# The nine engine orders of a two-stage transformer kernel, drawn up anew

## The chip, the cores and the metric

The kernel runs on all 8 cores of one Trainium2 chip. Each core takes two of the 16 batches, the cores exchange nothing, and every core runs the same program. The metric is the device time in microseconds of the slowest core. A core has the engines TensorE (PE in the profile, its weight loads PEld), VectorE (DVE), ScalarE (ACT), GpSimd (POOL) and SyncE (SP), which here only issues DMAs. Each engine works off its own list of instructions in order, and waits on semaphores that the others raise.

## The reference

```python
x = L0_attn_x                                   # (16, 512, 128) float32
x = x + 0.5 * ffn0(layernorm(x))                # q, k, v = x@Wq, x@Wk, x@Wv; 16 heads of 8
x = x + attn0(layernorm(x))                     # causal attention of 16 heads, with biases
x = x + 0.5 * ffn0(layernorm(x))
x = x + 0.5 * ffn1(layernorm(x))                # fp4: quantised x and weights, silu(gate) * up, down
x = x + attn1(layernorm(x))                     # linear attention (elu + 1), then an MLP with gelu
x = x + 0.5 * ffn1(layernorm(x))

def ffn0(x):                                    # all 512 x 512 scores of each head
    attn = softmax(einsum('bqd,bkd->bkq', q, k) / sqrt(128))
    z = gelu(l2_normalize(l2_normalize(einsum('bqk,bkv', attn, v) @ Wo) @ Wff))
```

In attn0 a key after the query is hidden; its scores are scaled by 1/sqrt(8).

## The kernel before

The code has two stages. Stage 1 (function `attention_layers`) does the first three lines of the reference: four passes of ffn0, named `f_*` with n = 0 to 3 (n = 0, 1 for batches 0 and 1 ahead of the attention, n = 2, 3 for them after it), and the causal attention `a_*` with n = 0, 1. Stage 2 (`fp4_and_linear_layers`) does the other three.

The program has no scheduler. Nine strings hold the order of the steps of each engine: STAGE1_SP, STAGE1_POOL, STAGE1_ACT, STAGE1_DVE, STAGE1_PE, and STAGE2_POOL, STAGE2_ACT, STAGE2_DVE, STAGE2_PE. A word such as `f_max:1.59-63` stands for the steps f_max of pass 1, tiles 59 to 63, one after the other. Each engine's program runs through its string and calls one small function for each step; what the function waits for is written in it and is the same wherever the step stands. Dependencies are thus kept by semaphores, and the strings say only what goes ahead of what on one engine.

One pass of ffn0 has these steps. f_stats and f_apply (VectorE) normalise the batch, f_xT turns it (TensorE, L989, copied out by ScalarE), f_q, f_k and f_v project it (TensorE L1084 and L995). q and k are split in bf16 parts (ScalarE L623 writes the first, VectorE L803 and L795 the rest, GpSimd L523 the last), SyncE spills the parts to DRAM (f_spill, L439 to L442) and stacks them back in the layout of the score product (f_stack, six or more DMAs each, L461). Then 64 score tiles of 128x512 follow: f_scores on TensorE (L1006), f_max on VectorE (L810), f_exps on ScalarE (L614, with its sum). Every eighth tile f_invert (L817) and GpSimd's values (L535) scale the values, and f_av (L1017) multiplies them. After that wo, zT, ff, the norms, gelu and f_x bring the pass to its end; they run under the next pass's tiles.

The causal attention has, for each batch, 44 a_max (TensorE L1033 with a mask L1035, VectorE L896), 40 a_scores (L1052), 40 a_exps (ScalarE L690), GpSimd's causal cut (L553), 16 a_av (L1068), and uT, a_u, cT, a_wo, a_x for its output. The maxima of a group of heads are turned (mT:n.0 to mT:n.3) and written as rows of the stacked operands by SyncE (rows:n.0 to rows:n.3, L469). a_q, a_k and a_v are its projections (L1118), a_spill and a_stack their way through DRAM. SyncE's a_stack waits for the spills of its batch, and stands in one queue with the rows.

The products of stage 1 share a ring of six PSUM banks, which `ring_banks` hands out in the order in which STAGE1_PE names them; so a step can't start before the one six ring steps earlier has been read.

pad:0.0 and pad:0.1 are ScalarE's clears of the stacked operands (L628, 3.6 us each), minus:0 a small DMA of constant rows, a_weights the turned weights of the attention (TensorE L1159, VectorE L867 to L870), w4 and w4_quantise the fp4 weights of stage 2 (copied at L1303 to L1305).

Stage 2 has two fp4 layers in units of four and two token tiles: silu, h, h_max, h_over, h_inv, h_exponent, h_shift, h_round on the way to hT and down; between them the linear attention: l_stats, l_apply, z_stats, qkv (L2075), features, the products mult1 and mult2 (L1555, L1563, on VectorE or GpSimd), their sums, attT, wo (L2090), x1 (L1938), fc and proj. bias:0 (VectorE, L1892 to L1900) splits the biases, and behind it SyncE sends them to the place where TensorE's qkv reads them (L1589); operands:0 prepares the weights of fc and proj.

## Time and profile before

| what | value |
|---|---|
| device time, three runs | 498.67, 500.26, 498.85 us |
| median | 498.85 us |
| span of the profiled execution, slowest core | 496.1 us |
| median less span | 2.75 us |
| spans of the eight cores | 489.8 to 496.1 us |
| busy: TensorE, VectorE, ScalarE, GpSimd | 370.8, 409.0, 319.0, 170.9 us |
| mean granted clock of TensorE on the core shown | 0.877 |

The profile is of one execution, on the slowest core. Each engine's busy time is the sum of its instructions' durations. The rows below have an idle time in square brackets: how long the engine stood before the instruction, and which instruction released it. A row with "x4" is a group of four instructions of one line that followed each other closely. SPq rows are SyncE's queue issuing DMAs. Stage 1 ends at about 341 us, stage 2 fills the rest.

### The profile page before, as it was taken

To read this page: it belongs to the slowest core of one execution; us is meant where nothing else is said; L and a number is where in the kernel's file an instruction comes from. 1 tells how busy PE (TensorE), PEld (TensorE's weight loads), DVE (VectorE), ACT (ScalarE), POOL (GpSimd) and SP (SyncE) were. 2 spreads that over 40 slices of the span, in tenths; PEclk is the share of its full clock that TensorE was granted. 3 is DMA by queue.
4 is the path that set the end of the run, shared out by engine and by line. 5 is a ranking of instruction groups with operands and counts; after the bars stand their busy time and mean duration, and the time that the engine had idled before them with its cause. 6 is when DMAs were issued, how large, how long until landed. Compare 5 with 4: busy or idle time off the path is not lost. (4 is left out here: it accounts for less than half of the span.)

```text
span 496.1 us, 6939 instructions; the slowest of 8 cores (489.8 to 496.1 us)
## 1 busy us (share of the span) xinstructions
PE 370.8 (75%) x2032; PEld 163.2 (33%) x2032; DVE 409.0 (82%) x954; ACT 319.0 (64%) x808; POOL 170.9 (34%) x256
## 2 busy tenths in 40 slices
PE   3658878597899988899887888835585903698666
PEld 1312213121354444442221222123263502266345
DVE  5998999969988659838989998866998599868892
ACT  4559999879568543789979989943334611545341
POOL 5243001120034411541011020033464796645571
PEclk9888999879999999999989999995858565599895
DMA  4555400024300351045005300000200000000001
GB/s 115 121 162 155 151 1 1 1 54 120 104 3 2 88 147 46 29 96 157 0 1 153 124 1 1 2 0 16 49 2 1 0 0 0 1 2 0 1 1 43
DMA packets 18176, 24.20 MB, mean 49 GB/s; under 512 B 3767, under 2 KB 15418, under 8 KB 17274
## 3 DMA queue, kind: packets, MB, share of 16 engines
q1 hardware_dynamic: 18138, 23.76, 17.0%
q8 instruction: 16, 0.26, 0.2%
q14 instruction: 22, 0.18, 0.1%
HBM read 16.74 MB, written 6.82 MB: 47 GB/s over the span
## 5 line engine op out<-in xcount | busy, mean ns | idle before, releaser
L614 ACT ACTIVATE exps<-ring,f_negmax 128x512 f32<-128x512 f32 x256 | 172.7, 773 | 20.7 <-DVE f_negmax L810 19.4
L810 DVE TENSOR_REDUCE f_negmax<-ring 128x1 f32<-128x512 f32 x256 | 157.0, 676 | 18.3 <-PE ring L1006 18.1
L1006 PE MATMUL ring<-qs,ks 125*128 125x512 bf16 x256 | 85.6, 402 | 30.9 <-ACT exps L614 26.0
L614 ACT ACTIVATION_READ_ACCUMULATOR exps<-ring,f_negmax 128x1 f32 x256 | 74.9, 292 | 0.0
L1017 PE MATMUL f_av<-exps,f_vs 128*32 128x512 f32 x512 | 69.9, 644 | 5.8 <-POOL f_vs L535 5.7
L1006 PEld LDWEIGHTS ring<-qs,ks 125*128 125x128 bf16 x256 | 21.9, 98 | 110.8 <-ACT exps L614 92.6
L535 POOL TENSOR_TENSOR f_vs<-f_v,f_inv 128x64 f32<-128x64 f32 x32 | 9.4, 294 | 137.8 <-DVE f_inv L817 137.8
L896 DVE TENSOR_REDUCE a_mx<-ring 128x1 f32<-128x384 f32 (+3 forms) x88 | 49.9, 629 | 5.9 <-PE ring L1035 5.7
L1033 PE MATMUL ring<-ks,qs 125*128 125x128 bf16 (+3 forms) x128 | 28.3, 301 | 3.2 <-DMA qs<-scratch_q 1.5
L2055 PE MATMUL s_down<-wdT,s_hqT 128*128 128x128 f32 (+1 forms) x96 | 20.1, 374 | 5.4 <-ACT s_hqT L1717 5.4
L1017 PEld LDWEIGHTS f_av<-exps,f_vs 128*32 128x32 f32 x512 | 12.5, 113 | 32.2 <-issue 19.5
L1052 PE MATMUL ring<-qs,ks 128*128 128x512 bf16 (+3 forms) x128 | 22.0, 301 | 0.5 <-DMA qs<-a_mrows 0.3
L1035 PE MATMUL ring<-mask_qk,identb 128*128 128x128 bf16 (+2 forms) x88 | 21.5, 244 | 0.0
L690 ACT ACTIVATE a_expsA<-ring 128x512 f32<-128x512 f32 x32 | 16.8, 598 | 6.5 <-PE ring L1052 6.4
L2055 PEld LDWEIGHTS s_down<-wdT,s_hqT 128*128 128x128 f32 (+1 forms) x96 | 18.1, 278 | 8.0 <-ACT s_hqT L1717 6.5
L2044 PE MATMUL s_hT<-ident,s_hq 128*128 128x128 f32 (+1 forms) x48 | 11.4, 363 | 9.2 <-POOL s_hq L1620 7.9
L1033 PEld LDWEIGHTS ring<-ks,qs 125*128 125x128 bf16 x128 | 10.8, 97 | 20.2 <-DVE a_mx L896 4.2
L523 POOL TENSOR_TENSOR parts_q<-rest_q,parts_q 128x512 bf16<-128x512 f32 x6 | 6.9, 1158 | 30.0 <-DVE parts_q L795 30.0
L690 ACT ACTIVATE a_expsB<-ring 128x512 f32<-128x512 f32 x32 | 16.6, 612 | 1.1 <-PE ring L1052 1.1
L2018 PE MATMUL s_turn_bank<-ident,s_att 128*128 128x128 f32 x8 | 2.2, 396 | 19.3 <-POOL s_att L1649 18.5
L1620 POOL TENSOR_TENSOR s_hq<-s_hy,s_h_scale 128x352 f32<-128x352 f32 x16 | 14.0, 884 | 6.3 <-DVE s_hy L1872 4.6
L1611 POOL TENSOR_TENSOR s_hy<-s_h,s_h_inv 128x352 f32<-128x352 f32 x16 | 13.7, 858 | 6.4 <-DVE s_h_inv L1858 5.8
(250 smaller groups left out, 740.8 us busy)
## 6 DMA issues: line engine op xcount, KB each, us to landing
ks<-scratch_k SPq DMA_DIRECT2D x36, 96.0 KB
qs<-scratch_q SPq DMA_DIRECT2D x36, 96.0 KB
ks<-scratch_k SPq DMA_DIRECT2D x18, 192.0 KB
qs<-scratch_q SPq DMA_DIRECT2D x18, 192.0 KB
scratch_q<-parts_q SPq DMA_DIRECT2D x6, 384.0 KB, 3.9
scratch_k<-parts_k SPq DMA_DIRECT2D x6, 384.0 KB, 4.4
scratch_q<-parts_q SPq DMA_DIRECT2D x6, 256.0 KB, 4.6
x<-in_L_attn_x SPq DMA_DIRECT2D x2, 256.0 KB, 3.6
```

What stands on the lines that cost most here:

```text
L614: act.activation(pt[q % NBUF][:, j, i * SEQ:(i + 1) * SEQ], bank("f_scores", n, r), ACT.Exp, bias=f_negmax[:, r % 16:r % 16 + 1], accum_ou ...
L690: act.activation(buffers[gi % len(buffers)][:, first:first + heads, :].rearrange("p j t -> p (j t)"), bank("a_scores", n, sl), ACT.Exp, sc ...
L810: dve.tensor_reduce(f_negmax[:, r % 16:r % 16 + 1], bank("f_scores", n, r), AX.X, ALU.max, negate=True).then_inc(f_max_done, 1)
L896: dve.tensor_reduce(a_mx[:, g % 2, t, first:first + heads], bank("a_max", n, sl)[:, 0:heads * width].rearrange("p (h w) -> p h w", w=width ...
L1006: pe.matmul(dst, ks[b][0:MROW, h, kb * P:(kb + 1) * P], qs[b][0:MROW, h, :], start=True, stop=True).then_inc(f_sc_pe, 1)
L1017: last = pe.matmul(f_av[VW * j:VW * (j + 1), :], f_vs[q][:, i, j, :], pt[b][:, j, i * SEQ:(i + 1) * SEQ], start=(q == 0 and i == 0), stop= ...
L1033: pe.matmul(dst[:, k * width:(k + 1) * width], qs[n][0:MROW, h, t * P:(t + 1) * P], ks[n][0:MROW, h, 0:width], start=(k == 0), stop=False)
L1035: last = pe.matmul(dst[:, 0:heads * width].rearrange("p (h w) -> p h w", w=width)[:, :, t * P:width], identb[:, :], mask_qk[:, :].unsqueez ...
L1052: last = pe.matmul(dst[:, at:at + SEQ - begin], ks[n][:, h, kb * P:(kb + 1) * P], qs[n][:, h, begin:SEQ], start=True, stop=True)
L1611: pool.tensor_tensor(blocks(hy[t]), blocks(h[t]), over(h_inv[t][:, :, :], HB), ALU.mult).then_inc(h_divided, 1)
L1620: pool.tensor_tensor(blocks(hq[t]), blocks(hy[t]), over(h_scale[t][:, :, :], HB), ALU.mult).then_inc(h_quantised, 1)
L2055: last = pe.matmul(ps_down[:, at * D:(at + 1) * D], hqT[t % 2][0:rows, c * P:(c + 1) * P], wdT[0:rows, c * D:(c + 1) * D], start=(c == 0), ...
```

## The change

All nine strings are replaced. Each holds the same steps as before, so that every engine has the same instructions with the same waits, in another order; since STAGE1_PE changes, the ring hands its six banks out in another order too. Steps that the text below speaks of are in the lines shown; a line "..." stands for what is left out, in both versions.

```diff
 STAGE1_SP = """
-    f_spill:0.0-1 f_stack:0.0-2 f_spill:1.0-1 minus:0 f_stack:1.0-2 a_spill:0.0-1 a_stack:0.0-2 rows:0.0-2
+    f_spill:0.0-1 f_stack:0.0-2 minus:0 f_spill:1.0-1 f_stack:1.0-2 a_spill:0.0-1 a_stack:0.0-2 rows:0.0-2
     a_spill:1.0-1 rows:0.3 a_stack:1.0-2 rows:1.0-2 f_spill:2.0-1 rows:1.3 f_stack:2.0-2 f_spill:3.0-1 f_stack:3.0-2
 """
...
 STAGE1_ACT = """
-    pad:0.0 xT:0 f_q:0 f_k:0 f_v:0 xT:1 pad:0.1 f_q:1 f_k:1 f_v:1 f_exps:0.0-63 f_exps:1.0-4 f_u:0 f_exps:1.5-15 zT:0
-    f_exps:1.16-19 gelu:0 f_exps:1.20-27 xT:2 f_exps:1.28-29 a_q:0 f_exps:1.30 a_k:0 f_exps:1.31-63 mT:0.0 f_u:1
-    a_exps:0.0-2 zT:1 a_exps:0.3-5 mT:0.1 a_exps:0.6-9 gelu:1 a_exps:0.10-19 xT:3 a_u:0.0 a_q:1 mT:0.2 a_k:1
-    a_exps:0.20-23 a_u:0.1 a_exps:0.24-28 mT:0.3 a_exps:0.29 a_u:0.2 a_exps:0.30-39 a_u:0.3 mT:1.0 cT:0 mT:1.1
...
-    xT:5 f_exps:2.35-36 f_q:3 f_exps:2.37 f_k:3 f_exps:2.38-39 f_v:3 f_exps:2.40-63 f_exps:3.0-6 f_u:2 f_exps:3.7-12
-    zT:2 f_exps:3.13-63 gelu:2 f_u:3 zT:3 gelu:3 q_xT:0
+    xT:0 f_q:0 f_k:0 pad:0.0-1 xT:1 f_v:0 f_v:1 f_q:1 f_k:1 f_exps:0.0-63 f_exps:1.0-3 f_u:0 f_exps:1.4-8 zT:0
+    f_exps:1.9-23 gelu:0.0 f_exps:1.24-31 xT:2 f_exps:1.32-35 a_q:0 f_exps:1.36-38 a_k:0 f_exps:1.39-63 f_u:1 mT:0.0
+    zT:1 a_exps:0.0-4 mT:0.1 a_exps:0.5-7 gelu:1.0 a_exps:0.8-17 xT:3 a_q:1 mT:0.2 a_k:1 a_exps:0.18-19 a_u:0.0
...
 """
 STAGE1_DVE = """
-    f_stats:0.0 f_apply:0 f_stats:1.0 w4_quantise:0.0-3 f_q:0 f_k:0 f_apply:1 w4_quantise:0.4-9 a_weights:0 f_q:1
-    f_k:1 w4_copy:0.0 f_max:0.0-10 f_invert:0.0 f_max:0.11-17 f_invert:0.1 f_max:0.18-25 f_invert:0.2 f_max:0.26-34
-    f_invert:0.3 f_max:0.35-41 f_invert:0.4 f_max:0.42-49 f_invert:0.5 f_max:0.50-58 f_invert:0.6 f_max:0.59-63
-    f_max:1.0-1 f_invert:0.7 f_max:1.2-12 f_invert:1.0 f_max:1.13-15 wo:0 f_invert:1.1 f_max:1.16-18 ff:0
-    f_max:1.19-25 f_x:0.0 a_stats:0.0 f_max:1.26-27 a_apply:0 f_invert:1.2 f_max:1.28-31 a_q:0 f_max:1.32-33
-    f_invert:1.3 f_max:1.34 a_k:0 f_max:1.35-41 f_invert:1.4 f_max:1.42-52 f_invert:1.5 f_max:1.53-61 a_max:0.0-4
-    f_invert:1.6 a_max:0.5-8 f_max:1.62 a_max:0.9 f_max:1.63 a_max:0.10-11 f_invert:1.7 a_max:0.12-20 wo:1 a_max:0.21
-    ff:1 a_max:0.22-27 a_v:0 a_max:0.28 f_x:1.0 a_stats:1.0 a_apply:1 a_max:0.29-35 a_q:1 a_k:1 a_max:0.36-43
-    a_u:0.0-1 a_v:1 a_u:0.2 a_max:1.0-21 a_u:0.3 a_max:1.22-28 a_x:0 f_stats:2.0 a_max:1.29-30 f_apply:2 a_max:1.31-34
-    f_q:2 f_k:2 a_max:1.35-43 a_u:1.0-1 f_max:2.0-6 a_u:1.2 f_max:2.7-10 f_invert:2.0 f_max:2.11-14 a_u:1.3
...
-    f_invert:2.6 f_max:2.59-63 f_max:3.0-1 f_invert:2.7 f_max:3.2-11 f_invert:3.0 f_max:3.12 wo:2 f_max:3.13-17
-    f_invert:3.1 ff:2 f_max:3.18-26 f_invert:3.2 f_max:3.27-33 f_invert:3.3 f_max:3.34-42 f_invert:3.4 f_max:3.43-50
-    f_invert:3.5 f_max:3.51-58 f_invert:3.6 f_max:3.59-63 f_invert:3.7 f_x:2.0 q_stats:0 wo:3 q_apply:0 scales_x:0
...
+    f_stats:0.0 f_apply:0 f_stats:1.0 f_q:0 w4_quantise:0.0-1 f_k:0 w4_quantise:0.2-4 f_apply:1 w4_quantise:0.5-9
+    f_k:1 f_q:1 w4_copy:0.0 f_max:0.0-10 f_invert:0.0 f_max:0.11-20 f_invert:0.1 f_max:0.21-29 f_invert:0.2
+    f_max:0.30-37 f_invert:0.3 f_max:0.38-46 f_invert:0.4 f_max:0.47-49 a_weights:0 f_max:0.50-54 f_invert:0.5
+    f_max:0.55-57 f_invert:0.6 f_max:0.58-63 f_max:1.0-2 f_invert:0.7 f_max:1.3-8 wo:0 f_max:1.9-11 f_invert:1.0
+    f_max:1.12-22 ff:0 f_max:1.23-24 f_invert:1.1 f_max:1.25-28 f_x:0.0 f_invert:1.2 a_stats:0.0 f_max:1.29-30
+    a_apply:0 f_max:1.31-36 f_invert:1.3 f_max:1.37-39 a_q:0 f_max:1.40-42 a_k:0 f_invert:1.4 f_max:1.43-52
+    f_invert:1.5 f_max:1.53-63 f_invert:1.6 a_max:0.0-3 f_invert:1.7 a_max:0.4-16 wo:1 a_max:0.17-21 ff:1
+    a_max:0.22-29 f_x:1.0 a_max:0.30 a_stats:1.0 a_max:0.31 a_v:0 a_apply:1 a_max:0.32-37 a_q:1 a_max:0.38-41 a_k:1
+    a_max:0.42-43 a_v:1 a_u:0.0-2 a_max:1.0-13 a_u:0.3 a_max:1.14-24 a_x:0 a_max:1.25 f_stats:2.0 a_max:1.26-30
+    f_apply:2 a_max:1.31-36 f_q:2 a_max:1.37-38 f_k:2 a_max:1.39-43 a_u:1.0-2 f_max:2.0-10 f_invert:2.0
...
+    f_max:2.44-50 f_invert:2.5 f_max:2.51-59 f_invert:2.6 f_max:2.60-63 f_max:3.0-3 f_invert:2.7 f_max:3.4-11
+    f_invert:3.0 f_max:3.12-22 f_invert:3.1 wo:2 f_max:3.23-25 f_invert:3.2 f_max:3.26-34 f_invert:3.3 f_max:3.35-43
+    f_invert:3.4 f_max:3.44-51 f_invert:3.5 f_max:3.52-56 ff:2 f_max:3.57-63 f_invert:3.6-7 f_x:2.0 q_stats:0 wo:3
+    q_apply:0 scales_x:0 ff:3 round_x:0 f_x:3.0
...
 STAGE1_PE = """
-    f_xT:0 f_q:0 f_k:0 f_v:0 a_weights:0 f_xT:1 f_q:1 f_k:1 f_v:1 w4:0.0-2 f_scores:0.0-14 f_av:0.0-1 f_scores:0.15-21
...
-    f_scores:1.57-58 f_av:1.11 f_scores:1.59-61 a_max:0.0-9 f_scores:1.62-63 a_max:0.10 f_av:1.12 a_max:0.11-14
-    f_av:1.13 a_max:0.15-17 mT:0.0 f_av:1.14-15 a_max:0.18-20 wo:1 a_max:0.21 a_scores:0.0-3 zT:1 ff:1 a_scores:0.4-6
-    mT:0.1 a_max:0.22 a_scores:0.7-9 a_max:0.23-28 a_v:0 a_scores:0.10-13 a_av:0.0 a_scores:0.14-15 a_av:0.1
-    a_scores:0.16-18 a_av:0.2 a_scores:0.19 a_max:0.29-30 a_av:0.3 a_xT:1 a_max:0.31-33 a_q:1 a_max:0.34-35 mT:0.2
-    a_k:1 a_max:0.36 a_av:0.4 a_max:0.37-41 a_av:0.5 a_scores:0.20-23 a_av:0.6 a_scores:0.24 a_av:0.7 a_max:0.42-43
-    a_scores:0.25-27 a_av:0.8 a_scores:0.28-29 mT:0.3 uT:0.0-1 a_v:1 a_av:0.9-11 a_scores:0.30-31 uT:0.2
-    a_scores:0.32-39 a_av:0.12 a_max:1.0-7 a_av:0.13 a_max:1.8-12 a_av:0.14 a_max:1.13-14 a_av:0.15 a_max:1.15-17
-    mT:1.0 a_max:1.18-21 uT:0.3 a_max:1.22-24 cT:0 a_max:1.25 mT:1.1 a_max:1.26-28 a_wo:0 a_scores:1.0-8 a_max:1.29-30
-    a_av:1.0 a_scores:1.9 a_max:1.31-33 f_xT:2 a_max:1.34 a_scores:1.10-11 f_q:2 f_k:2 mT:1.2 a_scores:1.12-15
...
-    uT:1.1 a_scores:1.30-37 a_av:1.8 a_scores:1.38-39 a_av:1.9-10 f_scores:2.0-4 a_av:1.11 f_scores:2.5-6 a_av:1.12
-    uT:1.2 f_scores:2.7 a_av:1.13 f_scores:2.8-9 a_av:1.14 f_scores:2.10 a_av:1.15 f_scores:2.11-14 f_av:2.0 uT:1.3
...
-    f_scores:3.0-6 f_av:2.14 f_scores:3.7-8 f_av:2.15 f_scores:3.9-12 wo:2 f_scores:3.13-14 f_av:3.0 zT:2
-    f_scores:3.15-17 f_av:3.1 ff:2 f_scores:3.18-20 f_av:3.2-3 f_scores:3.21-30 f_av:3.4-5 f_scores:3.31-38 f_av:3.6
...
+    f_xT:0 f_q:0 f_v:0 f_k:0 f_xT:1 f_q:1 f_v:1 f_k:1 w4:0.0-2 f_scores:0.0-14 f_av:0.0-1 f_scores:0.15-22 f_av:0.2
...
+    f_av:0.12-13 f_scores:0.61-63 f_scores:1.0-6 f_av:0.14-15 f_scores:1.7-8 wo:0 zT:0 f_scores:1.9-15 f_av:1.0
+    f_scores:1.16-20 f_av:1.1 ff:0 f_scores:1.21-27 f_av:1.2 f_scores:1.28-29 f_av:1.3-4 f_scores:1.30-31 a_xT:0
+    f_scores:1.32-35 f_av:1.5 f_scores:1.36 a_q:0 f_scores:1.37-39 a_k:0 f_scores:1.40-42 f_av:1.6-7
+    f_scores:1.43-49 f_av:1.8 f_scores:1.50 f_av:1.9 f_scores:1.51-55 f_av:1.10 f_scores:1.56-57 f_av:1.11
+    f_scores:1.58-63 a_max:0.0-4 f_av:1.12 a_max:0.5-13 f_av:1.13-15 a_max:0.14-15 mT:0.0 a_max:0.16-17 wo:1
+    a_max:0.18-20 zT:1 a_scores:0.0-1 a_max:0.21 ff:1 a_scores:0.2-6 mT:0.1 a_max:0.22-24 a_scores:0.7 a_max:0.25-30
+    a_scores:0.8-12 a_max:0.31 a_v:0 a_scores:0.13-17 a_max:0.32-34 a_xT:1 a_max:0.35-37 a_q:1 mT:0.2 a_max:0.38-39
+    a_av:0.0 a_max:0.40-41 a_k:1 a_scores:0.18 a_max:0.42 a_av:0.1-3 a_scores:0.19-20 a_max:0.43 a_scores:0.21-24
+    a_v:1 mT:0.3 a_scores:0.25-28 a_av:0.4-6 a_scores:0.29 a_av:0.7-8 uT:0.0-1 a_scores:0.30-34 a_av:0.9-11
+    a_scores:0.35 uT:0.2 a_scores:0.36 a_max:1.0-3 a_scores:0.37-38 a_av:0.12 a_max:1.4-8 a_av:0.13 a_max:1.9
+    a_scores:0.39 a_max:1.10-14 a_av:0.14-15 a_max:1.15 uT:0.3 mT:1.0 a_max:1.16-20 cT:0 a_max:1.21-23 a_scores:1.0
+    a_max:1.24 a_scores:1.1 a_wo:0 a_scores:1.2 mT:1.1 a_scores:1.3-5 a_max:1.25 a_scores:1.6-8 a_max:1.26 a_av:1.0
+    a_max:1.27-29 a_scores:1.9-11 a_max:1.30 a_scores:1.12-15 a_max:1.31-33 f_xT:2 a_max:1.34-36 f_q:2 a_max:1.37-38
+    mT:1.2 f_k:2 a_av:1.1-2 a_scores:1.16-17 a_max:1.39 a_av:1.3 a_max:1.40 a_scores:1.18-19 a_max:1.41-42
+    a_scores:1.20-21 a_max:1.43 a_av:1.4 a_scores:1.22-25 a_av:1.5 a_scores:1.26-27 mT:1.3 uT:1.0 a_av:1.6-7
+    a_scores:1.28-29 f_v:2 a_scores:1.30-34 a_av:1.8-11 uT:1.1 a_scores:1.35-38 uT:1.2 a_scores:1.39 f_scores:2.0-3
+    a_av:1.12-14 f_scores:2.4-6 a_av:1.15 f_scores:2.7-8 uT:1.3 f_scores:2.9-13 f_av:2.0 f_scores:2.14 cT:1
+    f_scores:2.15-17 f_av:2.1 f_scores:2.18-19 a_wo:1 f_scores:2.20-26 f_av:2.2 f_scores:2.27 f_av:2.3
...
+    f_av:3.5 f_scores:3.36-37 f_av:3.6 f_scores:3.38-41 f_av:3.7 f_scores:3.42-48 f_av:3.8-9 f_scores:3.49-51 ff:2
+    f_scores:3.52-56 f_av:3.10-11 f_scores:3.57-63 f_av:3.12-15 wo:3 zT:3 ff:3 q_xT:0
...
 STAGE2_POOL = """
...
-    scale_h:1.0 l_scale:0.0 scale_h:1.1 l_scale:0.1 divide_h:1.2-3 l_scale:1.0-1 scale_h:1.2-3 features:0.0-2
-    mult1:0.1 features:0.3 features:1.0 mult1:0.3 mult2:0.1 mult2:0.3 features:1.1 l_scale:2.0 mult1:1.1 den:0
...
+    l_scale:0.0 scale_h:1.0-1 l_scale:0.1 divide_h:1.2-3 l_scale:1.0 scale_h:1.2-3 features:0.0-2 l_scale:1.1
+    features:0.3 mult1:0.1 mult1:0.3 l_scale:2.0 mult2:0.1 mult2:0.3 features:1.0-1 den:0 mult1:1.1 divide:0
...
 STAGE2_DVE = """
-    q_stats:1 q_apply:1 q_stats:2 scales_x:1 h:0.0 h_max:0.0 round_x:1 h_over:0.0 bias:0 h_inv:0.0 h:0.1 h_max:0.1
-    h_exponent:0.0 h_over:0.1 h:0.2 h_inv:0.1 h_shift:0.0 h_max:0.2 h_exponent:0.1 h_over:0.2 h:0.3 h_inv:0.2
-    h_shift:0.1 h_max:0.3 h_exponent:0.2 h_over:0.3 h:1.0 h_inv:0.3 h_shift:0.2 operands:0 h_exponent:0.3 h:1.1
-    h_round:0.0 h_shift:0.3 h_round:0.1-3 h_max:1.0-1 h_over:1.0-1 h_inv:1.0-1 q_apply:2 h_exponent:1.0 scales_x:2
-    h_exponent:1.1 h_shift:1.0 round_x:2 h_round:1.0 q_x:0 l_stats:0 h_shift:1.1 h_round:1.1 l_apply:0 h:1.2 z_stats:0
-    h_max:1.2 h:1.3 q_x:1 shift:0.1 h_max:1.3 h_over:1.2-3 h_inv:1.2-3 l_stats:1 h_exponent:1.2-3 l_apply:1
-    h_shift:1.2 z_stats:1 h_shift:1.3 h_round:1.2-3 shift:1.1 mult1:0.0 sum1:0.0 q_x:2 mult1:0.2 l_stats:2 sum1:0.2
...
+    q_stats:1 h:0.0 q_apply:1 scales_x:1 h_max:0.0 h:0.1 round_x:1 h_over:0.0 h_max:0.1 h_inv:0.0 h_over:0.1 h:0.2-3
+    h_inv:0.1 h_exponent:0.0 h_max:0.2-3 h_shift:0.0 h_over:0.2-3 h_exponent:0.1 h_inv:0.2 h_round:0.0 h_inv:0.3
+    h_shift:0.1 q_stats:2 h_exponent:0.2-3 h_round:0.1 h:1.0-1 h_max:1.0 h_over:1.0 h_shift:0.2-3 h_round:0.2-3
+    h_inv:1.0 h_max:1.1 h_over:1.1 q_apply:2 h_inv:1.1 scales_x:2 h_exponent:1.0-1 q_x:0 h_shift:1.0 round_x:2
+    l_stats:0 h_shift:1.1 h_round:1.0-1 l_apply:0 h:1.2 z_stats:0 bias:0 h_max:1.2 shift:0.1 h_over:1.2 h:1.3
+    h_inv:1.2 q_x:1 h_max:1.3 h_over:1.3 h_exponent:1.2 h_inv:1.3 operands:0 l_stats:1 h_exponent:1.3 h_shift:1.2
+    h_round:1.2 h_shift:1.3 l_apply:1 h_round:1.3 mult1:0.0 z_stats:1 mult1:0.2 shift:1.1 sum1:0.0 q_x:2 sum1:0.2
+    sum1:0.1 l_stats:2 mult2:0.2 mult2:0.0 sum1:0.3 sum2:0.2 sum2:0.1 sum2:0.0 sum2:0.3 l_apply:2 mult1:1.0 invert:0
+    sum1:1.0-1 z_stats:2 mult2:1.0 shift:2.1 sum2:1.0 x1:0 x1_stats:0 sum2:1.1 shift:0.2 invert:1 mult1:1.2 sum1:1.2
...
 STAGE2_PE = """
...
-    attT:0 wo:0 zT:2 qkv:1.2-3 z2T:0 attT:1 fc:0.0-1 wo:1 proj:0.0-1 fc:0.2-3 proj:0.2-3 attT:2 z2T:1 wo:2 fc:1.0-2
...
+    zT:0 qkv:0.0-3 hT:1.2-3 down:1.2-3 zT:1 qkv:1.0-1 attT:0 wo:0 zT:2 qkv:1.2-3 attT:1 z2T:0 wo:1 fc:0.0-3
+    proj:0.0-2 z2T:1 proj:0.3 attT:2 wo:2 fc:1.0-3 proj:1.0-3 z2T:2 fc:2.0-3 proj:2.0-3 q_xT:3 gateup:2.0-1 q_xT:4
...
 """
```

## Rows read from the trace of the kernel before

**Rows 1.** Busy us by stage: PE, PEld, DVE, ACT, POOL; granted clock, DMA, GB/s

```profile
30.00:74.00 44.00, 36.12 (x180) 8.99 (x177) 40.27 (x73) 42.45 (x127) 8.13 (x9) 0.93 0.39 117
74.00:136.00 62.00, 50.11 (x257) 14.77 (x258) 54.86 (x126) 50.91 (x141) 8.12 (x16) 0.89 0.19 56
136.00:225.00 89.00, 81.54 (x665) 40.87 (x664) 64.34 (x160) 56.83 (x109) 33.06 (x69) 1.00 0.23 60
225.00:324.00 99.00, 82.69 (x464) 23.49 (x462) 89.58 (x193) 92.57 (x268) 11.16 (x23) 0.97 0.17 53
...
394.00:421.00 27.00, 7.02 (x24) 3.78 (x23) 26.44 (x30) 4.16 (x12) 19.12 (x11) 0.63 0.00 0
```

**Rows 2.** Timeline of the start: start, duration, engine, line, names, [idle before]

```profile
12.96 1.05 PE L995 MATMUL ring<-f_wraw,xnT 128*128 128x128 f32 x8
...
13.17 0.60 ACT L623 ACTIVATE parts_k<-ring 128x512 bf16<-128x512 f32 x1 [0.77 <-PE ring L1084]
...
18.96 3.61 ACT L628 ACTIVATE ks<-neg_half 128x4096 f32<-128x4096 f32 x1
...
20.78 1.91 PE L1084 MATMUL ring<-xnT,f_wk 128*128 128x512 f32 x2
...
25.30 0.68 DVE L803 SCALAR_TENSOR_TENSOR rest_q<-ring,parts_q 128x512 f32<-128x512 f32 x1
...
30.04 6.67 DVE L810 TENSOR_REDUCE f_negmax<-ring 128x1 f32<-128x512 f32 x11 [0.70 <-PE ring L1006]
```

**Rows 3.** Timeline of the second pass, VectorE and ScalarE

```profile
103.09 0.69 DVE L810 TENSOR_REDUCE f_negmax<-ring 128x1 f32<-128x512 f32 x1 [2.01 <-PE ring L1006]
105.52 0.75 DVE L876 SCALAR_TENSOR_TENSOR rest_q<-ring,a_bq,parts_q 128x512 f32<-128x512 f32 x1 [1.74 <-ACT parts_q L676]
...
109.68 4.27 DVE L810 TENSOR_REDUCE f_negmax<-ring 128x1 f32<-128x512 f32 x7
...
133.57 0.69 ACT L614 ACTIVATE exps<-ring,f_negmax 128x512 f32<-128x512 f32 x1 [3.52 <-DVE f_negmax L810]
```

**Rows 4.** Timeline of the causal attention, around SyncE's queue (SPq)

```profile
163.36 1.16 POOL L523 TENSOR_TENSOR parts_k<-rest_k,parts_k 128x512 bf16<-128x512 f32 x1 [0.36 <-DVE parts_k L795]
...
164.55 0.36 SPq L439 DMA_DIRECT2D scratch_k<-parts_k  x1
...
170.85 1.83 SPq L469 DMA_DIRECT2D qs<-a_mrows  x3
...
172.80 0.76 SPq L461 DMA_DIRECT2D ks<-scratch_k  x1
...
179.21 0.40 PE L1033 MATMUL ring<-ks,qs 125*128 125x128 bf16 x4 [1.07 <-DMA qs<-scratch_q]
```

**Rows 5.** DMA issues: names, KB each, median us from issue to landing

```profile
scratch_k<-parts_k SPq DMA_DIRECT2D x6, 384.0 KB, 4.4
...
s_ln_col<-in_L_attn_ln_w SPq DMA_DIRECT2D x2, 0.5 KB, 2.0
```

**Rows 6.** Timeline of the fourth pass, ScalarE

```profile
292.27 0.69 ACT L614 ACTIVATE exps<-ring,f_negmax 128x512 f32<-128x512 f32 x1 [1.78 <-DVE f_negmax L810]
```

**Rows 7.** Timeline of stage 2, the bias and the first projection

```profile
350.24 3.60 SPq L1589 DMA_DIRECT2D s_bias<-s_bparts  x5
...
377.40 0.17 DVE L1817 TENSOR_SCALAR s_l_vare<-s_l_mv 128x4 f32<-128x4 f32 x1
...
382.27 1.62 PE L2075 MATMUL s_pair<-s_wqkv,s_xnT 128*128 128x384 f32 x2 [0.96 <-ACT s_xnT L1743]
```

**Rows 8.** Timeline of the linear attention's products

```profile
429.74 2.62 POOL L1555 TENSOR_TENSOR s_prod<-s_f,s_va 128x1152 f32<-128x1152 f32 x1
430.01 3.57 DVE L1563 TENSOR_TENSOR s_prod<-s_f,s_kv 128x1152 f32<-128x1152 f32 x1
```

**Rows 9.** Timeline of the linear attention's output, VectorE

```profile
437.07 0.42 DVE L1938 TENSOR_TENSOR s_x<-s_out_bank,s_normed 128x256 f32<-128x256 f32 x1 [2.23 <-PE s_out_bank L2091]
```

87 lines of the change are left out of this document (40 added, 47 removed).

## The prediction

> **What bounds the kernel now.** I read the busy time by stage first, then the idle time in front of each instruction of the engine that is busiest there, then SyncE's queue. Every engine does the same work after the change, so only idle time can change, and the table of stages says how much of it there is [rows 1]. Of stage 1's stretches the reader should see the following. In the first pass (30 to 74 us, 64 score tiles) ScalarE is busy 42.45 of 44.00 us: it is the bound, and VectorE has 3.7 us to spare. In the second (74 to 136) VectorE is the busiest with 54.86 of 62.00, so 7.1 us are lost. In the causal attention of both batches (136 to 225; batch 1 from 180) TensorE is the busiest, 81.54 of 89.00. The third and fourth pass (225 to 324) lose 6.4 us on ScalarE (99.00 less 92.57). In stage 2 the stretch from 394 to 421 is VectorE's, 26.44 of 27.00 us: whatever enters it late leaves it late.
>
> The waits that end last have places. Passes: ScalarE stands 3.52 us before score tile 62 of pass two, because VectorE has put nine maxima of the causal attention in front of its maximum, and VectorE stands 2.01 and 1.74 us around the projection a_q:0, which TensorE and ScalarE deliver too late [rows 3]. Attention: SyncE issues in order, and the stack of batch 1 (a_stack:1.0) stands behind rows:0.3. The last spill, scratch_k, was issued at 164.55; rows:0.3 came only at 170.85 and took 1.83 us, so the stack's first DMA went at 172.80, and TensorE's first a_max of batch 1 could run at 179.21 [rows 4].
>
> **The parts of the change, with their price.**
>
> *The start, +2.2 us.* Before, the k half of f_q/f_k of batch 0 is copied by ScalarE until 13.77, and of the two clears of 3.6 us only one comes behind it (18.96, 3.61 us) [rows 2]. After, both clears come behind f_k:0, and f_v:0 stands ahead of f_k:0 on TensorE (1.05 us, the row at 12.96). So the clears end at about 13.8 + 1.0 + 7.2 = 22.0, which is 0.6 us sooner than 22.57, and the stack of batch 0 starts that much sooner. But xT:1 now stands behind the clears: 22.6; then TensorE does f_q:1, f_v:1 and f_k:1 (1.9, 1.05 and 1.9 us by the rows at 20.78 and 12.96), until 27.5; ScalarE copies f_k:1 until 28.1; VectorE, which now takes f_k:1, f_q:1 and w4_copy in that order, has the work of 25.30 to 29.34 in front of it (30.04 less 0.70 idle), 4.0 us: 32.1, and with a little for TensorE the first maximum comes at 32.2 instead of 30.04 [rows 2]. Ends: 0 if these steps run ahead, 3 if they run as slow as they did. a_weights (four copies, ahead of 25.30 before) moves into the first pass and is hidden by VectorE's 3.7 us to spare there; without that cover it would cost its time, about 1 us by the 1.05 us of the projection of the same four blocks. SyncE's minus:0 goes ahead of the spill of batch 1; that batch is wanted 30 us later, so nothing.
>
> *Second pass, -3.5 us.* f_max:1.62 and 1.63 now stand ahead of a_max:0.0, so the 3.52 us go [rows 3]. xT:2, a_q:0 and a_k:0 have four and three exponentials between them (before, two and one), so TensorE's projection has some 2 us in which ScalarE works on; the 2.01 and 1.74 us of VectorE go. wo:0 comes seven maxima sooner, ff:0 four later. VectorE's idle time falls from some 7 us to some 2.5; I take 3.5 us of it, with 1 us left for a TensorE that comes slow out of gelu:0 (the granted clock averages 0.89 of 2.4 GHz in this stretch, so parts of it are at 1.2 GHz [rows 1]). Ends: 0 and -6. What is late next: a_k:0, done on VectorE at 109.7, comes eight maxima later (4.9 us, at 4.27 for seven), plus the start's 2.2, less the 2.0 and 1.7: 113.1 [rows 3]. From there 1.2 us for GpSimd's split, 4.4 for the spill and 6.4 from the stack's first DMA to the first a_max (172.80 to 179.21) make 125.1 [rows 4, 5], just before a_max:0.0 wants it, at about 126.5: it began at some 127.9 (133.57 less its nine and the maximum behind them), the start and two maxima more put it 3.5 us later, and the waits that go ahead of it take 3.7 and some of the rest.
>
> *Causal attention, -1.0 us.* Nine steps of TensorE that stood ahead of mT:0.3 (a_av:0.4 to 0.8, a_scores:0.25 to 0.29) stand behind it now, and a_v:1 ahead: 4 us less. So rows:0.3 is no longer what the stack waits for; the landing of the spill is. a_k:1 itself has six more maxima in front of it on VectorE (some 3 us) and starts with the 1.3 us gained so far, so it is no sooner than 162. The stack then starts about 169.8 instead of 172.80, and a_max:1.0 follows at 176.2: 3.0 us sooner than before [rows 4]. Of that, 2.7 us are given back: between a_max:1.0 and f_scores:2.0 TensorE now also has a_scores:0.37 to 0.39, a_av:0.12, a_av:1.11 and uT:1.2, and it is the bound there [rows 1]. Of the 7.5 us that it loses in the attention of both batches now (89.00 less 81.54) about half lie in that stretch, for cT:0 and f_xT:2 among others, which stand better in the new order (a_u:0.3 eight maxima sooner, f_stats:2 three); I let 2.0 of them go. Up to f_scores:2.0: 3.0 - 2.7 + 2.0 = 2.3 us sooner, that is -1.0 beside the +2.2 and -3.5. Ends: +3 and -4.
>
> *Third and fourth pass, -2.0 us.* wo:2 and ff:2 stood five maxima apart, and ScalarE ran dry for 1.78 us [rows 6]; they now stand 34 apart, each behind a full ring. f_stats:3, f_apply:3 and f_q:3 are spread too. Of the 6.4 us of ScalarE's idle time 2.0 go. Ends: +1 and -4. The end of stage 1 has the same order of steps.
>
> *Stage 2, +1.1 us.* The five small bias DMAs start when bias:0 is done: they take 3.60 us to issue, from 350.24, where nobody waited, and one of this size lands after 2.0 us, so they are in about 5.6 us behind it [rows 5, 7]. bias:0 moves behind z_stats:0. Now z_stats:0 ends at 377.57 and qkv:0.0 starts at 382.27, 4.7 us later [rows 7]. After, it is bias:0 and 5.6; bias:0 is five operations on a few partitions, and at the 0.17 to 0.4 us of such small ones [rows 7, 9] an estimate of 1.5 us, so 7.1: qkv:0.0 comes 2.4 us later, and 1 us of that comes back from a front rid of bias and operands, and is lost again to q_x:0's new place behind q_stats:2. mult1:0.2 ahead of sum1:0.0 and z_stats:1 in idle time give 1 us back inside the full stretch [rows 1], so the attention of unit 0 is 2.3 us late. attT:1 and wo:1 now go ahead of z2T:0 and fc:0.0, which takes half of VectorE's wait of 2.23 us at 437.07 [rows 9] and leaves +1.1. Ends: -2 (the chain ahead of z_stats:0 is sooner by the 2.8 us of bias and operands) and +4 (nothing is given back). The end of the stage has its last hT/down pairs in almost the same order: 0.
>
> In the linear attention a product of GpSimd began at 429.74 and took 2.62 us; VectorE's, begun at 430.01, took 3.57 us and ended 1.2 us after GpSimd's [rows 8]. The Trainium skill, page "SBUF — State Buffer", section "Who interferes with whom", says that a VectorE instruction with two SBUF inputs and a GpSimd one that reads SBUF exclude each other and that the later one blocks; the trace agrees, since the 1.2 us are all that VectorE's did by itself. What it speaks against here is a rival below.
>
> **The sum.** +2.2 - 3.5 - 1.0 - 2.0 + 1.1 = -3.2 us on the span of 496.1, so 492.9. The median of the runs, 498.85, is 2.75 us above the profiled span; with the same 2.75 the forecast is **495.6 us**.
>
> **The rivals.**
> *More is gained: 491.1 us.* The start costs nothing and qkv:0.0 is not held by the bias, so that stage 2 keeps 1.2 us of wo:1: -3.5 - 1.0 - 2.0 - 1.2 = -7.7. For it: at the start TensorE was waited for by nobody, so its 1.9 us for a projection may shrink when it is; against it: both delays are in-order queues that the orders themselves show.
> *One product more is stretched: 497.9 us.* GpSimd's mult1:0.1 and mult1:0.3 (2.62 us each) now run back to back, and VectorE's mult1:0.2 comes behind mult1:0.0 and z_stats:1, where it can fall on the second. It would then take 3.57 us where 1.2 are its own: 2.3 more [rows 8]. By the page this is sure whenever they overlap; before, they didn't.
> *Nothing changes: 498.4 us.* TensorE is the bound from 136 to 225 with 9 of 10 us busy [rows 1], and what VectorE and ScalarE gain in the passes waits there. It decides if a_max:1.0 comes before TensorE has done batch 0's leftovers: then half of the -3.5 and the whole -1.0 vanish: 2.2 - 1.8 - 2.0 + 1.1 = -0.5. For it: the 2.7 us of work moved behind a_max:1.0.
> *Slower: 501.3 us.* The stack of the causal attention of batch 0 is late. If the way from the split to the first a_max takes the 15.9 us that batch 1's took (163.36 to 179.21 [rows 4]) and not 12.0, a_max:0.0 waits until 129.0 while the passes want it at 126.5: 2.5 of the 3.5 us are lost, and since the chain wo:1, ff:1, a_k:1 slips with it, the 1.0 us too. With the start at its end of 3 and the bias at its whole 2.4 that is 3.0 - 1.0 - 2.0 + 2.4 = +2.4. It decides from the point where the stack lands behind f_scores:1.63. Against it: batch 1's stack was held by rows:0.3, batch 0's has nothing ahead.
> *The change does not do what it says*: the orders hold the same steps, counted per engine (stage 1: 39, 97, 391, 440 and 581 steps; stage 2: 81, 88, 191 and 97), so I give this no chance of its own.
>
> **How the numbers follow.** Forecast (493.5 to 497.3) 0.34, more gained (below 493.5) 0.20, the stretched product 0.05, nothing 0.19, slower 0.22. The range takes in the first four and most of the slower case: 489.5 to 502. A measurement of this kernel can tell about 0.3% from no change, so 497.4 to 500.3 is "the same". Faster: 0.34 + 0.20 = 0.54; the same 0.05 + 0.19 = 0.24; slower 0.22.
>
> **What would show it.** The start: VectorE's first L810 at 32.2, with idle time ahead of a L803. Second pass: no wait of ScalarE over 1 us ahead of the last exponentials, a_q without the 1.74 us. Attention: the first L1033 of batch 1 at 176 with the stack's first DMA within 1 us of the spill's landing. Passes three and four: ScalarE's 1.78 us gone. Stage 2: L1589 issued behind z_stats:0 and qkv:0.0 ahead of nothing but them. It is wrong if the first L1033 of batch 0 waits for a DMA, or if TensorE's share in the causal attention falls below 0.9.

## The result and the profile after

| | before | after |
|---|---|---|
| median of four runs | 498.76 us | 512.27 us |
| lowest and highest | 497.90, 500.26 us | 511.45, 512.95 us |
| ratio to before, 95% interval | 1 | 1.0271 (1.0252 to 1.0291) |
| profiled span, slowest core | 496.1 us | 509.7 us |
| spans of the eight cores | 489.8 to 496.1 us | 506.7 to 509.7 us |

The new orders are 2.7% slower, where 495.6 us (489.5 to 502) was forecast. Some single executions, in the runs below too, fell in a slower state of the chip (one of inv_back's four took 526.62 us); they are left out of every median and ratio. Below, line numbers of the new kernel are one higher than before (L810 is L811), those of the experiments' kernels up to three higher. The page of the profile after, its first part:

```profile
span 509.7 us, 6939 instructions; the slowest of 8 cores (506.7 to 509.7 us)
...
PE 373.5 (73%) x2032; PEld 162.3 (32%) x2032; DVE 406.8 (80%) x954; ACT 319.8 (63%) x808; POOL 172.2 (34%) x256
```

The counts of instructions are those of before and the busy times within 3 us of them, so the 13.6 us are idle time. I then set the same step's start beside itself in both traces (the exponentials of ScalarE, the first products of TensorE), and took the differences from one milestone to the next:

| stretch, ended by | before, us | after, us | difference | predicted |
|---|---|---|---|---|
| the start, to the first maximum | 30.04 | 35.64 | +5.6 | +2.2 |
| first pass, first to last exponential | 42.8 | 50.2 | +7.4 | 0 |
| second pass and causal attention, to f_scores:2.0 | 151.2 | 152.3 | +1.1 | -4.5 |
| third and fourth pass, end of stage 1, to gateup:0.0 | 116.6 | 121.8 | +5.3 | -2.0 |
| stage 2, from gateup:0.0 to the end | 154.7 | 149.0 | -5.7 | +1.1 |

The table is of the slowest core of each kernel. The eight cores of one execution differ by up to some 3 us in a stretch; on their medians the five differences are +5.4, +7.6, +0.3, +5.0 and -5.6 us. Where it matters, the median core stands beside the slowest below.

Busy time by stage, after, with the stretches laid on the new milestones (first pass, second pass, causal attention, passes three and four); the columns are those of [rows 1]:

```profile
36.00:87.00 51.00, 39.47 (x182) 8.99 (x180) 40.68 (x77) 43.40 (x127) 4.60 (x13) 0.87 0.25 78
87.00:145.00 58.00, 44.56 (x213) 12.16 (x212) 49.74 (x115) 49.87 (x140) 7.62 (x13) 0.91 0.14 41
145.00:240.00 95.00, 87.95 (x723) 44.90 (x723) 69.13 (x174) 58.82 (x113) 33.71 (x71) 1.00 0.22 70
240.00:341.00 101.00, 80.78 (x441) 23.43 (x444) 89.33 (x191) 91.68 (x266) 11.05 (x24) 0.95 0.16 50
```

The first row is the one to look at: ScalarE, 42.45 of 44.00 us in [rows 1], is now busy 43.40 of 51.00. The bound of the pass has got 7.6 us of holes.

The start, after, in the timeline (start, duration, engine, line, names, idle time before and its releaser), VectorE's normalised x of batch 1 (f_apply:1), GpSimd's clears, and the first maximum:

```profile
17.23 3.51 POOL L510 MEMSET qs<- 128x4096 uint32 x1
18.39 6.45 DVE L789 TENSOR_SCALAR xn<-x,mv,rstd 128x128 f32<-128x128 f32 x4
20.67 3.51 POOL L510 MEMSET ks<- 128x4096 uint32 x1
24.89 1.11 PE L990 MATMUL ring<-ident,xn 128*128 128x128 f32 x4 [10.66 <-DVE xn L789]
35.64 1.87 DVE L811 TENSOR_REDUCE f_negmax<-ring 128x1 f32<-128x512 f32 x3
```

f_apply:1 is four short operations, 1.94 us before. It lasts until GpSimd's second clear (20.67 + 3.51 = 24.18) is over, and TensorE stands for it. The two clears, pad:1.0 and pad:1.1 of STAGE1_POOL, stood behind split_k:1 before, beside the score tiles. I had not costed their move.

The first pass, after, around one of its products with the values:

```profile
50.69 0.70 ACT L615 ACTIVATE exps<-ring,f_negmax 128x512 f32<-128x512 f32 x1
50.89 0.19 DVE L818 RECIPROCAL f_inv<-f_sums 128x8 f32<-128x8 f32 x1
51.17 0.29 POOL L536 TENSOR_TENSOR f_vs<-f_v,f_inv 128x64 f32<-128x64 f32 x1 [6.29 <-DVE f_inv L818]
51.52 1.93 PE L1018 MATMUL f_av<-exps,f_vs 128*32 128x512 f32 x8 [1.60 <-POOL f_vs L536]
54.03 2.48 DVE L811 TENSOR_REDUCE f_negmax<-ring 128x1 f32<-128x512 f32 x4 [1.79 <-PE ring L1007]
54.75 0.69 ACT L615 ACTIVATE exps<-ring,f_negmax 128x512 f32<-128x512 f32 x1 [1.27 <-DVE f_negmax L811]
...
64.74 1.93 PE L1018 MATMUL f_av<-exps,f_vs 128*32 128x512 f32 x8 [1.45 <-POOL f_vs L536]
67.99 1.08 PE L1018 MATMUL f_av<-exps,f_vs 128*32 128x512 f32 x8
```

Read it from the second line: f_invert:0.1 comes at 50.89, three maxima later in VectorE's order than before; GpSimd's values follow at once; f_av:0.2 of TensorE has stood 1.60 us for them, takes 1.93 us where the undisturbed one at 67.99 takes 1.08, and only behind it come score tiles for VectorE and ScalarE, which stand 1.79 and 1.27 us. The granted clock (last but two of each row) says why it took 1.93; the first three rows are of the new kernel, the last is of the kernel before:

```profile
42.00:46.00 4.00, 3.94 (x18) 0.69 (x17) 2.75 (x6) 4.00 (x13) 2.16 (x6) 0.50 0.40 117
50.00:54.00 4.00, 2.48 (x10) 0.48 (x11) 2.23 (x5) 3.49 (x12) 0.29 (x1) 0.63 0.42 125
62.00:66.00 4.00, 2.04 (x10) 0.39 (x10) 3.46 (x7) 4.00 (x15) 0.29 (x1) 0.83 0.01 2
```

```profile
42.00:74.00 32.00, 25.73 (x144) 6.54 (x143) 30.12 (x56) 32.00 (x97) 1.76 (x6) 1.00 0.28 81
```

TensorE was granted 0.50 (1.2 GHz) throughout 42 to 46 us, and part of the time in the others. A low clock ahead of the second inverse is nothing new: before, the same steps (36 to 40 us) had 0.57. What is new is that it comes back: before, the stretch from 42 to 74 us had 1.00 (2.4 GHz) throughout.

### The profile page after: what moved, and what is told of

The parts are those of the page before. It is cut to its first block and busy times, and to the rows that moved or that the text cites. A ratio compares the mean times of both kernels' runs of the same rounds, so it can differ in the third digit from the quotient of the medians.

```text
span 509.7 us, 6939 instructions; the slowest of 8 cores (506.7 to 509.7 us)
## 1 busy us (share of the span) xinstructions
PE 373.5 (73%) x2032; PEld 162.3 (32%) x2032; DVE 406.8 (80%) x954; ACT 319.8 (63%) x808; POOL 172.2 (34%) x256
## 5 line engine op out<-in xcount | busy, mean ns | idle before, releaser
L811 DVE TENSOR_REDUCE f_negmax<-ring 128x1 f32<-128x512 f32 x256 | 158.4, 678 | 26.7 <-PE ring L1007 26.0
L1007 PE MATMUL ring<-qs,ks 125*128 125x512 bf16 x256 | 87.4, 403 | 30.9 <-ACT exps L615 26.4
L1018 PE MATMUL f_av<-exps,f_vs 128*32 128x512 f32 x512 | 75.5, 692 | 11.2 <-POOL f_vs L536 10.9
L615 ACT ACTIVATION_READ_ACCUMULATOR exps<-ring,f_negmax 128x1 f32 x256 | 60.7, 237 | 0.0
L897 DVE TENSOR_REDUCE a_mx<-ring 128x1 f32<-128x384 f32 (+3 forms) x88 | 50.3, 632 | 1.6 <-PE ring L1036 1.5
L1053 PE MATMUL ring<-qs,ks 128*128 128x512 bf16 (+3 forms) x128 | 24.1, 301 | 2.7 <-DVE a_mx L897 1.4
L990 PE MATMUL ring<-ident,xn 128*128 128x128 f32 x24 | 4.7, 331 | 19.5 <-DVE xn L789 19.5
L908 DVE RECIPROCAL a_rden<-ring 128x16 f32<-128x16 f32 x8 | 2.1, 256 | 20.8 <-PE ring L990 20.7
L1709 ACT ACTIVATE s_hm<-s_hm,s_minus_magic 128x352 f32<-128x352 f32 x16 | 9.3, 586 | 13.1 <-DVE s_hm L1863 12.9
L2056 PE MATMUL s_down<-wdT,s_hqT 128*128 128x128 f32 (+1 forms) x96 | 16.5, 330 | 0.7 <-ACT s_hqT L1718 0.7
L1621 POOL TENSOR_TENSOR s_hq<-s_hy,s_h_scale 128x352 f32<-128x352 f32 x16 | 13.5, 858 | 8.4 <-DVE s_hy L1873 6.0
L545 POOL TENSOR_TENSOR f_rn<-f_ssq,neg_half 128x4 f32<-128x4 f32 x8 | 8.2, 1030 | 23.3 <-DVE f_ssq L828 23.3
```

The source lines that it names most:

```text
L615: act.activation(pt[q % NBUF][:, j, i * SEQ:(i + 1) * SEQ], bank("f_scores", n, r), ACT.Exp, bias=f_negmax[:, r % 16:r % 16 + 1], accum_ou ...
L811: dve.tensor_reduce(f_negmax[:, r % 16:r % 16 + 1], bank("f_scores", n, r), AX.X, ALU.max, negate=True).then_inc(f_max_done, 1)
L897: dve.tensor_reduce(a_mx[:, g % 2, t, first:first + heads], bank("a_max", n, sl)[:, 0:heads * width].rearrange("p (h w) -> p h w", w=width ...
L1007: pe.matmul(dst, ks[b][0:MROW, h, kb * P:(kb + 1) * P], qs[b][0:MROW, h, :], start=True, stop=True).then_inc(f_sc_pe, 1)
L1018: last = pe.matmul(f_av[VW * j:VW * (j + 1), :], f_vs[q][:, i, j, :], pt[b][:, j, i * SEQ:(i + 1) * SEQ], start=(q == 0 and i == 0), stop= ...
L1053: last = pe.matmul(dst[:, at:at + SEQ - begin], ks[n][:, h, kb * P:(kb + 1) * P], qs[n][:, h, begin:SEQ], start=True, stop=True)
```

## The experiments

Every edit keeps all instructions; only their order changes. Ratios are to the kernel before, with 95% intervals; us are medians. In the diffs a line stands for the part of an order that changes.

### The whole of stage 2

All four STAGE2 orders of the new kernel in the kernel before.

> The kernel before with the four new orders of stage 2 alone; stage 1 keeps its old ones. Theory (the traces of before and after, stage by stage: stage 1 is 19.3 us longer, from the first gateup to the end the new kernel is 5.7 us shorter): about 493.1 us, 0.988 of the kernel before. Rival, my prediction's term for stage 2 (+1.1 us, because the bias is late): 499.9 us. Second rival, that stage 2 gains only because a late stage 1 hands its data over in another state: between 496 and 499 us.

Measured: 495.23 us, 0.9928 (0.9909 to 0.9946). The new stage 2 is faster: 3.1 us by the medians, 4.4 us by the trace (154.7 us before, 150.3 here). My +1.1 us for it is refuted. The 4.4 is less than the 5.7 of the new kernel's trace, and the cores of s2_new itself show why: stage 2 takes 150.3 us on the five cores whose stage 1 ended as fast as before, and 148.4 to 149.1 on the three where its last steps were some 1.6 us or more slower, as they are on all cores of the new kernel. So a slow end of stage 1 goes with a shorter stage 2, and the new kernel has the slow end everywhere. This version is faster than both kernels.

### GpSimd's clears

pads_back undoes their move in the new kernel, b_pads_early makes it alone in the kernel before:

```diff
 STAGE1_POOL, pads_back against the new kernel
-    ... split_k:0 pad:1.0-1 split_q:1 split_k:1 values:0.0 constants:0 values:0.1-7
+    ... split_k:0 split_q:1 split_k:1 pad:1.0 values:0.0 pad:1.1 constants:0 values:0.1-7
 STAGE1_POOL, b_pads_early against the kernel before
-    ... split_q:0 split_k:0 split_q:1 split_k:1 pad:1.0 values:0.0 pad:1.1 values:0.1-7
+    ... split_q:0 split_k:0 pad:1.0-1 split_q:1 split_k:1 values:0.0-7
```

> The kernel after, with GpSimd's two clears of the second batch's operands (pad:1.0, pad:1.1) put back behind split_k:1, all else new. Theory: at 17.2 to 24.2 us these clears (3.5 us each) held VectorE's f_apply:1, which took 6.45 us instead of 1.94; without them beside it f_apply:1 takes about 1.9 us again, the first maximum comes at 31.5 us instead of 35.64, and the kernel takes 508.1 us (4.1 less). Rival: the start is late because ScalarE does both clears ahead of xT:1 and TensorE does f_v:1 ahead of f_k:1, as my prediction had it; then the first maximum stays within 1 us of 35.6 and the time within 1 us of 512.3.

> The kernel before with one part of the change alone: GpSimd's two clears of the second batch's operands (pad:1.0, pad:1.1) stand behind split_k:0, some 12 us sooner. Theory (GpSimd's clear and certain VectorE instructions exclude each other): the clears now run from 17.1 to 24.1 us, where VectorE has the fp4 weights; its two TENSOR_SCALARs there (0.74 us each in the trace of before) and the copies at 24.5 are held, one of them to over 2 us, and the first maximum comes 2 to 4 us later than 30.0, the kernel at 501 us. Rival: only f_apply's kind of instruction is held, or the loss at the start comes from ScalarE and TensorE: no VectorE instruction between 17 and 25 us is longer than in the trace of before, and the time stays within 1 us of the kernel before.

Measured: pads_back 507.30 us, 5.0 less than the new kernel's 512.27; b_pads_early 504.08 us, 1.0126 (1.0096 to 1.0155), 5.9 us more than the 498.21 of before. The timelines, pads_back first:

```profile
18.44 1.10 DVE L789 TENSOR_SCALAR xn<-x,mv,rstd 128x128 f32<-128x128 f32 x4
31.42 0.68 DVE L811 TENSOR_REDUCE f_negmax<-ring 128x1 f32<-128x512 f32 x1
```

```profile
15.15 8.64 DVE L789 TENSOR_SCALAR xn<-x,mv,rstd 128x128 f32<-128x128 f32 x4
23.72 1.31 DVE L1266 TENSOR_TENSOR a_expsA<-a_expsA,w_inv 128x1120 f32<-128x1120 f32 x1
16.44 3.51 POOL L510 MEMSET qs<- 128x4096 uint32 x1
19.89 3.50 POOL L510 MEMSET ks<- 128x4096 uint32 x1
```

Without the clears f_apply:1 takes 1.10 us and the first maximum comes at 31.42; with them alone, in the old order, it takes 8.64 us, until both clears are over (19.89 + 3.50 = 23.39). I had expected the fp4 weights' TENSOR_SCALARs to be the ones held; it was f_apply:1 again, whose last operations fell on the first clear. In the kernel before, the same clear ran from 29.12 to 32.63, beside the first of eleven maxima that took 6.67 us together [rows 2]; they follow each other at the same 0.60 us beside the clear and behind it: this TENSOR_REDUCE, which reads the ring in PSUM, is not held. The Trainium skill, page "SBUF — State Buffer", section "Who interferes with whom", says that GpSimd shares one port pair with VectorE as an exclusive lock, that a VectorE tensor_scalar in a two-port mode blocks wholly against it and that a tensor_reduce never does; all three fit these rows. It is the section I had drawn on for the linear attention, and I did not hold it against the clears. On the medians of the eight cores the first maximum comes at 35.7 us after, 32.6 in pads_back, 30.3 before and 36.4 in b_pads_early.

### The inverses of the first pass

inv_back puts five inverses back in the new kernel, both_back does that and pads_back's move; b_inv_late and b_inv_one move five and one of them in the kernel before:

```diff
 STAGE1_DVE, inv_back against the new kernel: the maximum in front of f_invert:0.1, 0.2, 0.3, 0.4, 0.5
-    20, 29, 37, 46, 54
+    17, 25, 34, 41, 49
 STAGE1_DVE, b_inv_late against the kernel before
-    17, 25, 34, 41, 49
+    20, 29, 37, 45, 54
 STAGE1_DVE, b_inv_one against the kernel before
-    f_max:0.18-25 f_invert:0.2 f_max:0.26-34
+    f_max:0.18-29 f_invert:0.2 f_max:0.30-34
```

> The kernel after, with f_invert:0.1 to 0.5 put back on VectorE to behind the maxima 17, 25, 34, 41 and 49 of the first pass (the new order has them behind 20, 29, 37, 46 and 54), all else new. Theory: TensorE works in order, and its f_av waits for the values that GpSimd scales with the inverse; a later inverse holds the score tiles behind f_av, and ScalarE runs dry. Then the first pass, 50.2 us from its first to its last exponential where before it was 42.8, comes back to 43 to 44 us, and the kernel takes 505 us, or less if the head of the second pass (another 2.7 us) comes with it. Rival: the pass is long because a_weights:0 and the late start push the second batch's stacking DMAs into it or because TensorE's own order splits f_av into single steps; then the pass keeps over 48 us and the time stays above 510.

> The kernel after with both undone: GpSimd's clears back behind split_k:1 and the five f_invert back. Theory: the two causes are one behind the other and add up: 4.1 + 7 or more, 501 us or a little less. Rival: they share a cause (a late start delays GpSimd and with it the values), so that both together give no more than the larger of the two, some 505 us.

> The kernel before with one inverse alone moved: f_invert:0.2 behind f_max:0.29 in place of f_max:0.25. Theory: f_av:0.4 waits some 2 us for the values, TensorE's clock falls to its lower level for it and f_av:0.5 (1.7 to 1.9 us each in place of 1.05), ScalarE, which is the bound of the pass, stands some 3 us, and nothing gives them back: 501.2 us. Rival: only the wait itself is lost, 2 us or less, as the clock stays up after a single gap: 499.5 to 500.2. Second rival: the ring's six tiles hide one late inverse: within 0.5 us of before.

> The kernel before with one part of the change alone: f_invert:0.1 to 0.5 of the first pass stand on VectorE behind the maxima 20, 29, 37, 45 and 54 (before: 17, 25, 34, 41 and 49). Theory: TensorE's f_av waits for the values at each of them, the score tiles behind it come late and its clock falls in the gaps; the first pass, 42.8 us, gets 4 to 7 us longer and the kernel takes 503 to 506 us. Rival: in the old order TensorE has more score tiles ahead of f_av, the waits are hidden and the time stays within 1.5 us of the kernel before; then the loss of the new order is that of TensorE's order and not of VectorE's.

| kernel | median | ratio (interval) | first pass, slowest core | first pass, median of eight cores (range) |
|---|---|---|---|---|
| before | | 1 | 42.8 us | 42.9 us (41.8 to 43.1) |
| after | 512.27 us | 1.0271 (1.0252 to 1.0291) | 50.2 us | 50.5 us (47.6 to 50.9) |
| pads_back | 507.30 us | 1.0169 (1.0149 to 1.0188) | 50.3 us | 47.7 us (46.8 to 50.3) |
| inv_back | 508.17 us | 1.0206 (1.0178 to 1.0234) | 46.6 us | 44.5 us (43.8 to 46.6) |
| both_back | 503.79 us | 1.0117 (1.0092 to 1.0143) | 43.9 us | 43.9 us (43.8 to 45.1) |
| b_inv_one | 501.81 us | 1.0067 (1.0046 to 1.0089) | 46.2 us | 46.1 us (45.4 to 46.5) |
| b_inv_late | 513.34 us | 1.0318 (1.0296 to 1.0340) | 61.5 us | 58.6 us (54.8 to 61.5) |

One inverse four tiles late costs 3.3 us, as the theory had it. In its trace the pair of products before, the pair that waits for the late inverse, VectorE behind it, and the clock:

```profile
43.73 1.92 PE L1017 MATMUL f_av<-exps,f_vs 128*32 128x512 f32 x16 [0.47 <-POOL f_vs L535]
51.43 3.64 PE L1017 MATMUL f_av<-exps,f_vs 128*32 128x512 f32 x16 [2.12 <-POOL f_vs L535]
55.65 2.48 DVE L810 TENSOR_REDUCE f_negmax<-ring 128x1 f32<-128x512 f32 x4 [4.09 <-PE ring L1006]
```

```profile
46.00:50.00 4.00, 2.40 (x8) 0.58 (x6) 3.98 (x7) 4.00 (x14) 0.00 (x0) 1.00 0.34 95
50.00:54.00 4.00, 2.57 (x14) 0.59 (x16) 1.56 (x4) 2.88 (x10) 0.30 (x1) 0.52 0.49 130
```

TensorE stands 2.12 us, its clock falls from 1.00 to 0.52, and the pair takes 3.64 us in place of 1.92. Five late ones cost 15 us by the medians and 15.7 us of the pass on the median core (18.7 on the slowest), two to three times what I expected, although nothing but five reciprocals of 0.19 us has moved. The trace of b_inv_late, one period, and its clock:

```profile
50.34 4.87 DVE L810 TENSOR_REDUCE f_negmax<-ring 128x1 f32<-128x512 f32 x8 [3.59 <-PE ring L1006]
51.06 0.69 ACT L614 ACTIVATE exps<-ring,f_negmax 128x512 f32<-128x512 f32 x1 [3.13 <-DVE f_negmax L810]
55.13 0.19 DVE L817 RECIPROCAL f_inv<-f_sums 128x8 f32<-128x8 f32 x1
55.74 3.07 PE L1017 MATMUL f_av<-exps,f_vs 128*32 128x512 f32 x16 [2.12 <-POOL f_vs L535]
59.39 1.29 DVE L810 TENSOR_REDUCE f_negmax<-ring 128x1 f32<-128x512 f32 x2 [3.52 <-PE ring L1006]
```

```profile
46.00:50.00 4.00, 3.38 (x17) 0.69 (x18) 0.74 (x3) 1.93 (x6) 0.29 (x1) 0.57 0.37 110
54.00:58.00 4.00, 2.25 (x16) 0.51 (x16) 1.87 (x5) 3.20 (x10) 0.29 (x1) 0.80 0.60 184
```

It is a loop: the inverse is late, TensorE waits 2.1 us in front of two f_av, the clock falls, the f_av and the score tiles behind them are slow, VectorE comes 3.5 us late to its next maximum, and since the inverse stands behind a fixed maximum, it is late again. Counted in the orders, the five inverses stand four or five tiles ahead of the f_av that need them in the kernel before and two or three in the new one; b_inv_late, which leaves TensorE's old order, has one tile or none, so its 15 us are not the price in the new kernel. That price is 4.1 us by the medians (inv_back) or 3.5 (both_back against pads_back), and 6.0 or 3.8 us of the pass on the median core. Both put the inverses back to five to eight tiles ahead, so they undo a little more than the change. both_back shows that the two causes add up: 8.5 us of the 13.5, against 5.0 and 4.1 alone. It missed the 501 us expected, as inv_back missed its 505.

### The second pass and the causal attention

head_back is both_back with two more steps put back; b_fix2 makes my prediction's step alone in the kernel before:

```diff
 head_back against both_back, STAGE1_DVE and STAGE1_POOL
-    f_max:1.12-22 ff:0 f_max:1.23-24 f_invert:1.1 f_max:1.25-28
+    f_max:1.12-20 f_invert:1.1 f_max:1.21-22 ff:0 f_max:1.23-28
-    z1:0 z2:0 values:1.1-2
+    z1:0 values:1.1 z2:0 values:1.2
 b_fix2 against the kernel before, STAGE1_DVE (STAGE1_PE likewise)
-    f_max:1.53-61 a_max:0.0-4 f_invert:1.6 a_max:0.5-8 f_max:1.62 a_max:0.9 f_max:1.63 a_max:0.10-11
+    f_max:1.53-63 a_max:0.0-4 f_invert:1.6 a_max:0.5-11
```

> Both earlier parts undone (clears and five f_invert), and in the second pass f_invert:1.1 put behind f_max:1.20 in place of behind ff:0 and two more maxima, and GpSimd's z2:0 behind values:1.1 in place of ahead of it; the rest new. Theory: f_av:1.2 stood 2.0 us for values:1.1, then ran at the lower clock (1.9 us in place of 1.05); ScalarE lost 2.0 us before exponential 24. That goes: 2 to 3 us less than the 503.8 us of both undone, 501.2. Rival: the wait only moves to gelu:0 and f_x:0, which close the loop of the pass, since z2:0 itself now comes later: within 0.7 us of 503.8.

> The kernel before with one part of the change alone: f_scores and f_max 1.62 and 1.63 stand ahead of a_max:0.0 on TensorE and VectorE. My prediction's step: ScalarE's wait of 3.52 us ahead of exponential 62 goes and shortens the kernel by most of it, 495.5 us. Rival (from the trace of the new kernel, where exponential 63 gained 4 us and the causal attention behind it gave them back): exponential 63 comes 3.5 us sooner, but a_max:0.0 two tiles later, TensorE is the bound from there, and the time stays within 1 us of the kernel before.

Measured: head_back 501.57 us, 2.2 less than both_back, as expected. b_fix2 498.59 us, 0.9998 (0.9976 to 1.0019): no change, although the wait is gone. In its timeline the last exponential of the pass and ScalarE's next instruction, where [rows 3] has the wait of 3.52 us:

```profile
130.13 0.72 ACT L615 ACTIVATE exps<-ring,f_negmax 128x512 f32<-128x512 f32 x1
...
137.28 0.59 ACT L699 ACTIVATE a_mrows<-ring 12x512 bf16<-12x512 bf16 x1 [6.33 <-PE ring L1132]
```

The last exponential comes 4.6 us sooner (134.76 before), and ScalarE stands 6.33 us behind it, since TensorE's first a_max is 0.9 us later and the maxima of the causal attention set the pace from there (a_max:0.20 at 139.45, before 139.25). The 3.52 us were idle time of an engine that nobody waited for.

The new kernel's own trace says the same of the causal attention. SyncE's rows:0.3, the first DMA of batch 1's stack, and TensorE's first a_max of batch 1:

```profile
183.21 1.83 SPq L470 DMA_DIRECT2D qs<-a_mrows  x3
185.16 0.77 SPq L462 DMA_DIRECT2D ks<-scratch_k  x1
193.01 0.39 PE L1034 MATMUL ring<-ks,qs 125*128 125x128 bf16 x4
```

The last spill was issued at 180.17. So the stack starts 5.0 us behind it, where it was 8.25 [rows 4]; rows:0.3 is still just ahead of it. But the first a_max, which waited for the stack before, has no idle time in front of it now: TensorE was busy with batch 0 until then, and what the stack gained is worth nothing. From the last exponential of the second pass to the first of the third the median core takes 95.4 us, before 91.3, and the second pass 55.9, before 59.6: what one gained the other gave back.

### The fourth pass and the end of stage 1

b_p4_new takes all new orders from the fourth pass on, b_p4_ff puts ff:2 back into the middle; tail_back is both_back with f_invert:3.6 back in its place; b_inv36 makes that inverse late alone:

```diff
 b_p4_new against the kernel before, STAGE1_DVE from behind f_invert:2.7 (the other engines likewise)
-    f_max:3.12 wo:2 f_max:3.13-17 f_invert:3.1 ff:2 ... f_max:3.51-58 f_invert:3.6 f_max:3.59-63 f_invert:3.7
+    f_max:3.12-22 f_invert:3.1 wo:2 ... f_max:3.52-56 ff:2 f_max:3.57-63 f_invert:3.6-7
 b_p4_ff against b_p4_new
-    f_max:3.26-34 ... f_max:3.52-56 ff:2 f_max:3.57-63
+    f_max:3.26-30 ff:2 f_max:3.31-34 ... f_max:3.52-63
 tail_back against both_back (STAGE1_PE: f_av:3.12 ahead of f_scores:3.63)
-    f_max:3.57-63 f_invert:3.6-7
+    f_max:3.57-58 f_invert:3.6 f_max:3.59-63 f_invert:3.7
 b_inv36 against the kernel before (STAGE1_PE: f_av:3.12 behind f_scores:3.63)
-    f_max:3.51-58 f_invert:3.6 f_max:3.59-63 f_invert:3.7
+    f_max:3.51-63 f_invert:3.6-7
```

> The kernel before with the new orders of the fourth pass and of the end of stage 1 alone (TensorE from behind f_av:2.15, ScalarE from f_exps:3.7, VectorE from behind f_invert:2.7, GpSimd from behind values:2.7). My prediction's step: most of its -2.0 us for passes three and four lies here (ScalarE's wait of 1.78 us between wo:2 and ff:2 goes), 497 us. Theory from the two traces: the stretch from exponential 3.0 to the end of stage 1 is 4.2 us longer in the new order, whatever went before: 502.5 us. Rival: most of that came with the late start and the state of TensorE's clock; then within 1 us of the kernel before.

> As b_p4_new, but ff:2 stands behind tile 30 of the pass on TensorE and VectorE, and GpSimd's z1:2 and z2:2 together ahead of values:3.3; wo:2, zT:2 and the inverses stay in their new places. Theory: ff:2 behind tile 51 and maximum 56 put 2.3 us of VectorE's work in front of its last seven maxima, when nothing else was left to hide it; in the middle of the pass it is hidden: 1.5 to 2.5 us less than b_p4_new. Rival: the cost is the inverses' (f_invert:3.6 and 3.7 at the end) and the wait for wo:2 and zT:2; then within 0.7 us of b_p4_new.

> Both earlier parts undone (clears and five f_invert), and at the end of the fourth pass f_invert:3.6 put back behind f_max:3.58 and TensorE's f_av:3.12 ahead of f_scores:3.63; ff:2 stays late. Theory: with the inverse behind the last maximum f_av:3.12 to 3.15 all ran behind the last exponential, at the lower clock (1.9 us each, before only the last two and at 1.05), and f_u:3 came 5.3 us behind the last exponential in place of 2.7: 2.4 us less than 503.8, so 501.4. Rival: ff:2's late place holds ScalarE and VectorE at the end anyway; the end of stage 1 stays within 0.7 us.

> The kernel before with one inverse moved at the end of the fourth pass: f_invert:3.6 behind f_max:3.63 and TensorE's f_av:3.12 behind f_scores:3.63. Theory: f_av:3.12 to 3.15 then all run behind the last exponential after a gap in which TensorE's clock falls to its lower level (1.9 us each, where the first two were done under the tiles and the last two took 1.05): ff:3 comes 10 us or more behind exponential 3.63 in place of 8.0, and the kernel takes 501 us. Rival: the loss at the end of stage 1 is that of wo:2, zT:2 and ff:2 in the pass: the distance stays under 8.7 us and the time within 0.7 us of before.

Measured: b_p4_new 501.45 us, 1.0066 (1.0045 to 1.0087); b_p4_ff 501.78 us, 1.0066 (1.0041 to 1.0091); tail_back 502.92 us, 1.0115 (1.0079 to 1.0150), which can't be told from both_back's 1.0117; b_inv36 497.71 us, 0.9981 (0.9958 to 1.0003). So the new fourth pass alone costs the kernel before some 3 us, my -2.0 is refuted, and ff:2's place has no part in it: that theory fell. The distance from the last exponential to ff:3 takes one of two values, about 8 us or well over 9. Before it is 7.98 us on seven cores; after, 9.65 to 10.6 on all, as in b_p4_new and, at 10.3 or more, in both_back; b_inv36 7.98 on all; tail_back 7.8 on five cores and 9.4 on the other three. The order does not settle it alone: s2_new, whose stage 1 is the old one, has 7.98 on five cores and 9.5 to 10.3 on three. TensorE there, after and in b_inv36:

```profile
339.79 5.98 PE L1018 MATMUL f_av<-exps,f_vs 128*32 128x512 f32 x32 [2.86 <-POOL f_vs L536]
```

```profile
323.09 1.92 PE L1018 MATMUL f_av<-exps,f_vs 128*32 128x512 f32 x16 [1.68 <-POOL f_vs L536]
325.64 1.93 PE L1018 MATMUL f_av<-exps,f_vs 128*32 128x512 f32 x16 [0.63 <-POOL f_vs L536]
```

and the granted clock there in the new kernel:

```profile
336.00:339.00 3.00, 0.39 (x1) 0.10 (x1) 3.00 (x6) 3.00 (x10) 0.16 (x1) 0.79 0.01 3
339.00:342.00 3.00, 2.21 (x12) 0.59 (x16) 0.56 (x3) 2.97 (x8) 0.59 (x2) 0.50 0.00 0
```

The last four products take 5.98 us, most of it at the lower clock, behind 3 us of near idleness, and 3.85 us at the upper one (b_inv36, granted 1.00 there). A late last inverse alone does not bring the clock down in the old pass; in the new one putting it back helps on five cores, but not on the slowest, so the time stays. What brings it down in the new pass besides the inverse was not isolated; wo:2 and zT:2 in one block (TensorE stands 1.63 us for zT:2, ScalarE 1.70 us in front of an exponential soon behind it) are the likeliest, argued and not shown.

### Parts of stage 2, and a step of the start

s2_bias is s2_new with bias:0 early; s2_back takes only the last part of the new stage 2; s2_aw is s2_new with a_weights:0 in the first pass:

```diff
 s2_bias against s2_new, STAGE2_DVE
-    ... round_x:1 h_over:0.0 h_max:0.1 ... z_stats:0 bias:0 h_max:1.2
+    ... round_x:1 h_over:0.0 bias:0 h_max:0.1 ... z_stats:0 h_max:1.2
 s2_aw against s2_new, STAGE1_DVE (STAGE1_PE: behind f_av:0.9)
-    a_weights:0 f_q:1 f_k:1 w4_copy:0.0 ... f_max:0.42-49
+    f_q:1 f_k:1 w4_copy:0.0 ... f_max:0.42-46 a_weights:0 f_max:0.47-49
```

> The kernel before with the new orders of stage 2, but bias:0 put back early, behind h_over:0.0. My prediction's step: with bias:0 late, the biases land 7.1 us behind z_stats:0 and hold qkv:0.0, so putting it back gives 2 us more than the new stage 2 alone: 493.0 us where that has 495.2. Rival (in the new kernel the last bias DMA was issued at 400.3 and qkv:0.0 started at 401.5 on ScalarE's zT:0, reading the bias as its last instruction): the bias was just in time, qkv:0.0 stands as far behind z_stats:0 as before or at most the 1.3 us of bias:0 closer, and the time stays within 1 us of 495.2.

> The kernel before with the new orders of the last part of stage 2 alone (from q_xT:3 on TensorE and ScalarE, from l_x:0 on VectorE, from q_scale:3 on GpSimd: the MLP's end and the second fp4 layer); the first part keeps its old orders. Theory (milestones of the traces: from h:2.0 to the end the new kernel is 2.7 us shorter, the part ahead of it 1.8 to 3.0): 495.6 to 496.1 us, 2.7 us less than before. Rival: the gain hangs on the new handover (l_x:2 behind q_apply:4) in an attention that comes out in the new order; then within 0.7 us of the kernel before.

> The kernel before with the new orders of stage 2 and, from the new start, a_weights:0 alone moved into the first pass (TensorE behind f_av:0.9, VectorE behind f_max:0.46). Theory: VectorE's four copies (0.8 to 1.1 us) stood on the path from f_q:1 to the first maximum; in the pass they are hidden, as ScalarE is its bound: 0.8 to 1.0 us less than s2_new, ratio to the kernel before 0.991 (that has 0.993). Rival: the start waits for TensorE's w4 and the stack anyway, or the copies push a f_av in the pass: ratio 0.993 or above.

Measured: s2_bias 496.97 us, 0.9965 (0.9949 to 0.9981), that is slower than s2_new by 0.4% where my step had it 0.4% faster; s2_back 497.22 us, 0.9976 (0.9962 to 0.9991), some 1.3 us, half of what was expected; s2_aw 494.98 us, 0.9930 (0.9914 to 0.9945), the same as s2_new. Two views, s2_new and then s2_bias, the end of z_stats:0 and the first qkv:

```profile
378.60 0.17 DVE L1818 TENSOR_SCALAR s_l_vare<-s_l_mv 128x4 f32<-128x4 f32 x1
385.41 1.62 PE L2076 MATMUL s_pair<-s_wqkv,s_xnT 128*128 128x384 f32 x2 [2.45 <-issue]
386.95 0.50 PE L2078 MATMUL s_pair<-s_bias,s_ones 3*128 3x384 bf16 x1
```

```profile
381.25 0.17 DVE L1818 TENSOR_SCALAR s_l_vare<-s_l_mv 128x4 f32<-128x4 f32 x1
387.48 0.88 PE L2076 MATMUL s_pair<-s_wqkv,s_xnT 128*128 128x384 f32 x2 [1.49 <-ACT s_xnT L1744]
```

With the late bias qkv:0.0 starts 6.6 us behind z_stats:0, with the early one 6.1: the bias costs 0.6 us at most, since qkv:0.0 reads it as its last instruction. Early, it stands in the chain to z_stats:0. What that costs depends on the core. On the four cores of s2_bias whose stage 1 ended fast (7.98 us) z_stats:0 ends 36.0 us behind gateup:0.0, on the five such cores of s2_new 35.3, and the whole of stage 2 is even a little shorter, 149.6 us against 150.3. On three cores where it ended slowly z_stats:0 ends 38.0 to 38.2 us behind gateup:0.0, against 34.7 on the three such cores of s2_new, and stage 2 takes 151.5 to 152.5 us against 148.4 to 149.1. The two traces shown are of one core of each kind. So the loss is that of the slowest cores; why they lose twice the bias' own 1.6 us wasn't tried. In s2_aw the four copies left the start and the first maximum did not move:

```profile
30.52 2.59 PE L1009 MATMUL ring<-qs,ks 125*128 125x512 bf16 x7 [3.94 <-DMA qs<-scratch_q]
30.95 2.48 DVE L813 TENSOR_REDUCE f_negmax<-ring 128x1 f32<-128x512 f32 x4 [1.68 <-PE ring L1009]
```

VectorE was done at 29.27 (the last copy at 29.00, 0.27 us) and stood 1.68 us for TensorE, which stood 3.94 us for the stack's DMA: in the old start the stack of batch 0, not VectorE, sets the first tile. Nor is the move hidden: the first pass takes 44.2 us on the median core in s2_aw, 42.7 in s2_new. Most of it is given back behind the pass: the whole span is 0.5 us longer on the median core and 0.4 shorter on the slowest.

Where stage 2 gains was not isolated further, but the traces show one thing. In the kernel before, a product mult2 of VectorE fell on one of GpSimd's (398.51 to 401.13); it is the first row, and the second has two such products of VectorE in s2_new:

```profile
399.30 3.04 DVE L1563 TENSOR_TENSOR s_prod<-s_f,s_kv 128x1152 f32<-128x1152 f32 x1
```

```profile
402.34 2.62 DVE L1564 TENSOR_TENSOR s_prod<-s_f,s_kv 128x1152 f32<-128x1152 f32 x2
```

Before, two of VectorE's eight products took 2.9 to 3.0 and 3.5 to 3.6 us in place of 1.35, on all eight cores (the second is that of [rows 8]); in s2_new and in the new kernel all take 1.35 but for the first, 1.87 on some cores. That is 3.9 us of VectorE's time, and from qkv:0.0 to gateup:2.0 s2_new takes 71.1 us where before took 74.6. It is argued, not shown, that the one is the cause of the other.

## Why the prediction was wrong

*The start, +2.2, measured +5.6.* The step as far as it went holds: without the clears' move the first maximum comes at 32.6 us on the median core in pads_back and 32.2 in both_back, where 32.2 was forecast (30.3 before; equal cores differ by 2 us). The failed part is what it left out: GpSimd's pad:1.0 and 1.1 were moved past split_q:1, and the text followed the orders of ScalarE, TensorE, VectorE and SyncE, but not GpSimd's. Its price is 5.0 us in the medians of the runs; on the median core it is 3.1 in the start (35.7 less 32.6) and 2.8 in the first pass (50.5 less 47.7). The price of a_weights' move was nothing for the kernel, as forecast, but not for the reason given: VectorE was not what the old start waited for, and in the pass its 3.7 us to spare did not hide it (44.2 us in s2_aw, 42.7 without).

*The first pass, 0, measured +7.4: the step that failed most.* It was read as ScalarE's, busy 42.45 of 44.00 us, and of the new order only a_weights was costed; the later places of the five inverses were put at nothing without a reason, and so was what a late f_av does to the tiles behind it and to TensorE's clock. A bound engine with nothing to spare was taken as cover, when it was the thing to protect. On the median core it is +7.6: without the clears' move and the late inverses 1.0 us are left (both_back), which a_weights would account for. The inverses alone are 3.8 to 6.0 us of the pass and 3.5 to 4.1 of the kernel's time; in the old order a single late one costs 3.3.

*The second pass, -3.5, and the attention, -1.0; measured +1.1 together.* The wait of 3.52 us went, as said, and was worth nothing (b_fix2). The stack of batch 1 did start 3.3 us sooner behind its spill, and nobody waited for it any more. That was the mechanism of the rival "nothing changes": TensorE is the bound from a_max:0.0 on. At the head of the pass a further 2 us were lost to f_invert:1.1 and z2:0 (head_back), the same mechanism as in the first pass. The rival "slower" named the stack of the causal attention as its cause; the first a_max waited for no DMA there, so the sign was in the list, but its mechanism wasn't.

*Third and fourth pass, -2.0, measured +5.3.* The spread of wo:2 and ff:2 was read as a gain. The new fourth pass alone costs 3 us, and the end behind it is slow because TensorE's clock is at its lower level. The prediction also says that the end of stage 1 has the same order of steps; it hasn't: f_invert:3.6 and f_av:3.12 moved behind the last score tile and ff:2 near to it. Of these only the inverse was seen to matter, on five of eight cores (tail_back).

*Stage 2, +1.1, measured -5.7 in this kernel and -4.4 alone.* The terms as written make +0.3, not +1.1 (2.4 for the bias, less 1 inside the full stretch, less 1.1 for wo:1), which would not have helped. The bias' late place was mis-sized: +2.4 forecast, at most 0.6 measured. The larger miss lies behind qkv:0.0: -2.1 forecast, -5.5 measured in s2_new (108.3 us from there to the end, before 113.8 on most cores). Some 2 of them are the end of the stage, which was put at nothing and is worth 1.3 us by itself (s2_back), and 3.5 the linear attention, where the prediction feared one more product of VectorE held by GpSimd (mult1:0.2 took its usual 1.36 us) and did not see that two such collisions of the old order would go.

*The sum.* 5.6 + 7.4 + 1.1 + 5.3 - 5.7 = 13.7, but for rounding the 13.6 us between the spans. Undone by runs are 8.5 us (both_back) and 2.2 more (head_back) by the medians; the fourth pass with its end and the 2 us of the start are most of what is left, and the gain of stage 2 stands against it. Open is what in the fourth pass lowers the clock.

## What to carry to other kernels

Where one engine feeds a ring in order and a second step of the loop stands in the same queue, what counts for a short step like the inverse is how many tiles lie between it and the product that needs it, not the engine's load: walk each such pair through both orders, and do it first in the stage whose bound has no idle time. A wait in front of an engine is worth its length only if the stage behind it waits for that engine; ask what starts when it goes. When orders are compared, compare every engine's, GpSimd's too, and look at what kind of VectorE instruction now lies beside each long GpSimd one.

## What was not expected of the hardware

- GpSimd's clears of 3.5 us held VectorE's TENSOR_SCALARs (128x128, float32) from 1.1 to 6.45 and 8.64 us, and left the maxima, TENSOR_REDUCEs of the ring, at their 0.61 us.
- TensorE's granted clock turned a wait of 2.12 us into a loss of 3.3 (b_inv_one): one f_av takes 1.93 us at the lower level and 1.08 at the upper one (after), and the level was found low behind some gaps of 1.5 to 3 us and not behind others (b_inv36 stood 1.68 us at the end of stage 1 and kept 1.00).
- At the end of stage 1 the same program gave 7.8 us on five cores and 9.4 on the other three (tail_back), and 7.98 on five and 9.5 to 10.3 on three (s2_new): what the clock does there differs from core to core.
